# Transposes of the norm stage on TensorE, plain Wq loads, own tokens first, squares of the attention stage on VectorE, eight token units moved into feed forward

### Which function is being tuned?

```python
xn = layernorm(x)                                    # x: (4, 4096, 1024) f32
# attention: 8 heads of 256, keys and values through a latent of 64
q = xn @ Wq.T;  lat = xn @ Wkv_down.T                # (.., 2048), (.., 64)
k = lat @ Wk_up.T;  v = lat @ Wv_up.T
attn_out = (softmax(q @ k.T / 16) @ v) @ Wo.T
# feed forward, each operand of each product quantized in blocks of 16:
#   scale = max(|block|) / 6, values rounded to the FP4 grid 0, .5, 1, 1.5, 2, 3, 4, 6
h   = silu(Q(xn) @ Q(w_gate).T) * (Q(xn) @ Q(w_up).T)     # 2816 wide
ffn = Q(h) @ Q(w_down).T
out = x + attn_out + ffn
```

### What was edited?

In the norm stage GpSimd writes the normalized tile, TensorE transposes it by `ident` into PSUM, and ScalarE evicts it. Wq, Wk_up and Wkv_down are loaded as f32 by the sync queue and cast to bf16 by GpSimd. The pairs are taken in order, so that the eight own tiles' pairs come first, and queries follow their chunk and `Wab`. Of the 16 units of tokens 4 stay in the norm stage, 4 lie in the attention stage, and 8 lie in the feed forward, one behind each of the first eight tiles. In the attention stage VectorE squares. `gate_up` waits for the units of Wg and Wu only, and `down` for those of Wd.

```diff
-X_LATER = [t for t in range(16) if t % 2 == 1]
+X_NOW = [2, 6, 10, 14]
+X_ATT = [0, 1, 3, 4]
+X_FFN = [5, 7, 8, 9, 11, 12, 13, 15]
+UNITS = [("x", t, 0, D) for t in X_NOW]
+KA = len(UNITS)
+UNITS += [("x", t, 0, D) for t in X_ATT]
+UNITS += [("g", i, 0, D) for i in range(22)] + [("u", i, 0, D) for i in range(22)]
+K_GU = len(UNITS)
+UNITS += [("d", i, c0, cl) for i in range(8) for c0, cl in HGR]
+KF = len(UNITS)
+for _t in range(16):
+    UNITS += [("h", _t, c0, cl) for c0, cl in HGR]
+    if _t < len(X_FFN):
+        UNITS.append(("x", X_FFN[_t], 0, D))
...
         @blk.gpsimd
...
-            for j in range(4):
-                e.dma_start(out=Wq_b[:, 4 * j:4 * j + 4, :], in_=Wq_view[:, 4 * j:4 * j + 4, :]).then_inc(d_wqj[j], 16)
+            for p in range(16):
+                e.wait_ge(s_rs, p + 1)
+                for a in range(2):
+                    t = 2 * p + a
+                    if t >= 4:
+                        e.wait_ge(s_tr, t - 3)
+                    e.tensor_scalar(out=xnb[t % 4][:, :], in0=xr[p % 3][:, a, :], scalar1=rstd[:, t:t + 1],
+                                    scalar2=nmr[:, t:t + 1], op0=ALU.mult, op1=ALU.add).then_inc(s_apply, 1)
...
+                if p in (2, 4, 6, 8):
+                    j = (p - 2) // 2
+                    e.wait_ge(d_wqj[j % 2], 16 * (j // 2 + 1))
...
+                    for c in range(4):
+                        op = e.tensor_copy(out=Wq_b[:, c, :], in_=Wq_f[j % 2][:, c, :])
+                    op.then_inc(s_wc, 1)
...
-                    e.tensor_tensor(out=Mb[k % 2][:, 0:cl], in0=win[k % 3][:, 0:cl], in1=win[k % 3][:, 0:cl],
-                                    op=ALU.mult).then_inc(s_m, 1)
...
         @blk.tensor
...
+            def transposes(p):
+                for t in (2 * p, 2 * p + 1):
+                    e.wait_ge(s_apply, t + 1)
+                    if t >= 2:
+                        e.wait_ge(s_trev, t - 1)
+                    for c in range(KC):
+                        mm = e.transpose(psT[:, (t % 2) * 1024 + c * 128:(t % 2) * 1024 + (c + 1) * 128],
+                                         xnb[t % 4][:, c * 128:(c + 1) * 128], ident[:, :])
+                    mm.then_inc(s_tr, 1)
...
-            e.wait_ge(d_qo[0], 16 * ((NQO + 1) // 2))
-            e.wait_ge(d_qo[1], 16 * (NQO // 2))
+            for k in (K_GU - 2, K_GU - 1):
+                e.wait_ge(out_of(k)[1], out_of(k)[2] + 16)
             for t in range(16):
                 gate_up(t)
-                if t == 0:
+                if t == 1:
                     e.wait_ge(s_ev, 16)
+                    for k in (KF - 2, KF - 1):
+                        e.wait_ge(out_of(k)[1], out_of(k)[2] + 16)
                 if t >= 1:
                     down(t - 1)
...
         @blk.scalar
...
+            def evict_t(p):
+                for t in (2 * p, 2 * p + 1):
+                    e.wait_ge(s_tr, t + 1)
+                    e.activation(out=xnT[:, :, t * 128:(t + 1) * 128],
+                                 in_=psT[:, (t % 2) * 1024:(t % 2 + 1) * 1024].rearrange("p (c n) -> p c n", c=KC),
+                                 func=AF.Identity).then_inc(s_trev, 1)
...
         @blk.vector
...
+            def to_grid(k):
...
                 v.scalar_tensor_tensor(out=s3, in0=s3, scalar=SHRINK,
                                        in1=rcp[:, 0:NB].unsqueeze(2).broadcast_to([128, NB, 16]),
                                        op0=ALU.mult, op1=ALU.mult).then_inc(s_w, 1)
+                if KA <= k < KF:
+                    v.wait_ge(s_w, k + 1)
+                    v.tensor_tensor(out=Mb[k % 2][:, 0:F], in0=win[k % 3][:, 0:F], in1=win[k % 3][:, 0:F],
+                                    op=ALU.mult).then_inc(s_mv2, 1)
...
+            for k in range(KF, NU):
+                kind, t, g0, _ = UNITS[k]
+                if kind == "h":
...
+                else:
+                    load_normal(k)
+                to_grid(k)
+                if k > KF:
+                    from_grid(k - 1)
+                if kind == "h" and g0 == 0 and t >= 2:
+                    add(t - 2)
```

More of the change, by code:

```diff
@@ L33, with att_units, loads_before, queries_after @@
 VO_AT = [3, 4, 5, 6]
[L36 to L47, removed]
-X_LATER = [t for t in range(16) if t % 2 == 1]
+X_NOW = [2, 6, 10, 14]
[12 more added lines that the diff above has]
+        UNITS.append(("x", X_FFN[_t], 0, D))
+NU = len(UNITS)
+UNIT_OF = {u[:3]: k for k, u in enumerate(UNITS)}
+def att_units(it):
+    n = KF - KA
+    return range(KA + n * it // 16, KA + n * (it + 1) // 16)
+def loads_before(k):
+    return sum(1 for m in range(k % 3, k, 3) if m >= KA and UNITS[m][0] != "h")
+def queries_after(ci):
+    return [(j, ci - 1 - j) for j in range(4) if 0 <= ci - 1 - j < 4]
 def event(it):
@@ L136, in build_program @@
[L136 to L139, removed]
+    st = [at(f"st{i}", [128, 2, 2, 6], F32, R4 + 26624 + 96 * i) for i in range(2)]
+    mv = at("mv", [128, 32, 2], F32, R4 + 26816)
+    sd = at("sd", [128, 32], F32, R4 + 27072)
+    km = at("km", [128, 8], F32, R4 + 27200)
+    qm = at("qm", [128, 8], F32, R4 + 27232)
+    kmx = at("kmx", [128, 1], F32, R4 + 27264)
@@ L146, in build_program @@
[L146 to L153, removed]
+    xqT = [at(f"xqT{i}", [128, KC, 128], BF16, R4 + 30720 - 2048 * i) for i in range(2)]
@@ new lines, in build_program @@
+    const = at("const", [128, 168], F32, R4 + 30720)
+    ident = at("ident", [128, 128], BF16, R4 + 31392)
+    sel = at("sel", [128, 32], BF16, R4 + 31648)
+    selk = at("selk", [128, 128], BF16, R4 + 31712)
+    ones = at("ones", [128, 128], F32, R4 + 31968)
+    R5 = R4 + 32768
+    eps = at("eps", [128, 1], F32, R5)
+    negB = at("negB", [128, 8], F32, R5 + 32)
+    rstd = at("rstd", [128, 32], F32, R5 + 64)
+    nmr = at("nmr", [128, 32], F32, R5 + 192)
+    bm = at("bm", [128, 64], F32, R5 + 320)
@@ L155, in build_program @@
+    scl = [at(f"scl{i}", [128, 64], F32, R5 + 576 + 256 * i) for i in range(2)]
+    rcp = at("rcp", [128, 64], F32, R5 + 1088)
+    rs = at("rs", [128, 2, 8], F32, R5 + 1344)
+    rrs = at("rrs", [128, 2, 8], F32, R5 + 1408)
     psS = [es.enter_context(nc.psum_tensor(f"psS{i}", [128, 1024], F32)) for i in range(3)]
     psC = es.enter_context(nc.psum_tensor("psC", [128, 1024], F32))
+    psT = psS[1].bitcast(BF16)
     d_const, d_wkv, d_wku, d_wvu = [sem(n) for n in ("d_const", "d_wkv", "d_wku", "d_wvu")]
@@ L183, in build_program, with unit_rows, out_of, mains @@
     WoT_view = WoT.rearrange("(c p) d -> p c d", p=128)
[L186 to L193, removed]
+    def unit_rows(k):
+        kind, i, c0, cl = UNITS[k]
         src = {"x": x_tok, "g": Wg, "u": Wu, "d": Wd}[kind]
         return src[i * 128:(i + 1) * 128, c0:c0 + cl]
-    def units_by(it):
-        return (NU * (it + 1)) // 16
+    def out_of(k):
+        if k < KF:
+            return wqo[k % 2], d_qo[k % 2], 16 * (k // 2)
+        return hqo[(k - KF) % 3], d_ho[(k - KF) % 3], 16 * ((k - KF) // 3)
+    def mains(ci):
+        first = sum(1 + len(queries_after(c)) for c in range(ci))
+        return range(first, first + 1 + len(queries_after(ci)))
+    N_MAIN = 8 + 16
     with nc.Block() as blk:
@@ L204, in _ @@
         def _(e):
[L205 to L227, removed]
+            def load_x(p):
                 if p >= 3:
                     e.wait_ge(s_apply, 2 * (p - 2))
[L230 to L253, removed]
@@ L254, in _ @@
-            for w, u in enumerate(units):
-                kind, i, c0, cl = u
-                if kind == "x":
[L257 to L266, removed]
+                    e.wait_ge(s_xin, sum(1 for t in X_NOW if t < 2 * (p - 2)))
@@ new lines, in load_x, with load_wq, load, put @@
+                e.dma_start(out=xr[p % 3][:, :, :], in_=xr_view[:, p, :, :]).then_inc(d_x[p % 3], 16)
+            def load_wq(j):
+                if j >= 2:
+                    e.wait_ge(s_wc, j + 1)
+                e.dma_start(out=Wq_f[j % 2][:, :, :], in_=Wq_view[:, 4 * j:4 * j + 4, :]).then_inc(d_wqj[j % 2], 16)
+            def load(k):
+                e.wait_ge(s_qo, k - 2)
+                e.dma_start(out=win[k % 3][:, 0:UNITS[k][3]], in_=unit_rows(k)).then_inc(d_win[k % 3], 16)
+            def put(k):
+                kind, i, c0, cl = UNITS[k]
+                e.wait_ge(s_qo, k + 1)
+                buf, done, _ = out_of(k)
+                if kind == "x":
+                    e.dma_start(out=xq_scr[i * 128:(i + 1) * 128, :], in_=buf[:, :]).then_inc(done, 16)
+                    return
+                if kind == "g":
+                    dst = WgT[:, :, i * 128:(i + 1) * 128]
+                elif kind == "u":
+                    dst = WuT[:, :, i * 128:(i + 1) * 128]
+                elif kind == "d":
@@ L277, in _ @@
[L277 to L281, removed]
-            e.wait_ge(s_av, 256)
[L283 to L287, removed]
-                    e.dma_start(out=hqT[t % 2][:, c0 // 128:(c0 + cl) // 128, :], in_=hqo[g][:, 0:cl],
```

(199 more changed lines are left out.)

370 lines of the change are left out of this document (121 added, 249 removed).

### Where does the old version spend its time?

The page is one execution under the profiler, slowest core; times in us unless marked ns, Lnnn a source line. Parts: engine busy times, 40 slices in busy tenths (PEclk is TensorE's granted clock), DMA queues, the critical chain, the costliest instruction groups (busy, mean ns, idle before and its releaser), DMA issues.

```text
span 1432.0 us, 18196 instructions; the slowest of 8 cores (1421.5 to 1432.0 us)
## 1 busy us (share of the span) xinstructions
PE 993.8 (69%) x5764; PEld 411.6 (29%) x5818; DVE 1148.9 (80%) x1259; ACT 701.9 (49%) x772; POOL 307.4 (21%) x239
## 2 busy tenths in 40 slices
PE   0013286745767556775567576489999999999993
PEld 0001032212222112221122222144444444444441
DVE  5377727899999999999999999588778888688872
ACT  2134457957969668895679887121122211222210
POOL 2000012234344443443444434400000000000000
PEclk9966698978989889898889898799999999999997
DMA  9977529123333333333333333212222322223321
GB/s 182 179 188 179 143 57 195 68 74 96 94 92 96 89 96 96 97 96 80 92 101 91 86 98 97 63 49 65 65 58 58 85 79 58 65 58 70 72 72 43
DMA packets 204765, 133.26 MB, mean 93 GB/s; under 512 B 179584, under 2 KB 179584, under 8 KB 204672
## 3 DMA queue, kind: packets, MB, share of 16 engines
q1 hardware_dynamic: 187088, 101.74, 28.8%
q0 software_dynamic: 17584, 30.35, 9.3%
HBM read 86.58 MB, written 12.71 MB: 69 GB/s over the span
## 4 chain that ended last, share of the span: by engine, by line
DVE 38%; PE 34%; issue 16%; DMA 4%; SPq 3%; ACT 3%; DVEq 1%; ACTq 0%; POOL 0%; POOLq 0%
DVE win L720 14%; PE psC L553 10%; PE psS L534 9%; PE psS L537 9%; DVE bm L700 7%; DVE win L718 6%; DVE rcp L706 3%; SPq L212 3%; DMA xr<-x_tok 2%; PE psC L547 2%; PE psS L441 2%; DVE st L783 1%; DVE scl L703 1%; DMA Wvu_b<-Wvu 1%; ACT P L662 1%
## 5 line engine op out<-in xcount | busy, mean ns | idle before, releaser
L662 ACT ACTIVATE P<-psS,negB 128x1024 bf16<-128x1024 f32 x512 | 518.1, 1158 | 154.2 <-PE psS L477 153.9
L503 PE MATMUL psC<-P,latN 128*64 128x512 bf16 x2048 | 287.9, 402 | 225.1 <-DVE sraw L838 139.9
L360 POOL TENSOR_TENSOR Mb<-win 128x1024 bf16<-128x1024 f32 (+1 forms) x76 | 196.5, 2585 | 373.4 <-DVE win L708 373.4
L681 ACT ACTIVATE gs<-psS 128x512 f32<-128x512 f32 x96 | 54.0, 562 | 367.5 <-PE psS L537 332.0
L503 PEld LDWEIGHTS psC<-P,latN 128*64 128x64 bf16 x2048 | 116.9, 113 | 397.5 <-issue 360.9
L720 DVE SCALAR_TENSOR_TENSOR win<-Mb,win 128x1024 f32<-128x1024 bf16 (+1 forms) x84 | 210.1, 2501 | 8.7
L534 PE MATMUL psS<-WgT,xqT 128*128 128x512 bf16 (+1 forms) x754 | 167.9, 363 | 22.4 <-DMA xqT<-xq_scr 18.2
L537 PE MATMUL psS<-WuT,xqT 128*128 128x512 bf16 (+1 forms) x752 | 166.9, 362 | 0.8
L475 PE MATMUL psS<-qT,latT 64*128 64x512 bf16 x512 | 158.6, 390 | 11.2 <-ACT P L662 7.4
L477 PE MATMUL psS<-qT,latT 64*128 64x512 bf16 x512 | 162.0, 398 | 0.0
L553 PE MATMUL psC<-WdT,hqT 128*128 128x512 bf16 x689 | 153.7, 379 | 0.8
(11 more groups left out here) (79 smaller groups left out, 853.2 us busy)
## 6 DMA issues: line engine op xcount, KB each, us to landing
xr<-x_tok SPq DMA_DIRECT2D x16, 1024.0 KB, 7.0
win<-Wg SPq DMA_DIRECT2D x22, 512.0 KB, 3.8
win<-Wu SPq DMA_DIRECT2D x22, 512.0 KB, 3.9
win<-Wd SPq DMA_DIRECT2D x16, 512.0 KB, 3.8
xo<-x_tok POOLq DMA_DIRECT2D x16, 512.0 KB, 3.5
o_out<-xo POOLq DMA_DIRECT2D x16, 512.0 KB, 4.8
Wq_b<-Wq POOLq DMA_DIRECT2D x4, 1024.0 KB, 42.4
xq_scr<-wqo SPq DMA_DIRECT2D x16, 256.0 KB, 2.5
```

The lines of the kernel that those rows point to most:

```text
L360: e.tensor_tensor(out=Mb[k % 2][:, 0:cl], in0=win[k % 3][:, 0:cl], in1=win[k % 3][:, 0:cl], op=ALU.mult).then_inc(s_m, 1)
L503: mm = e.matmul(psC[a * 64:(a + 1) * 64, n * 512:(n + 1) * 512], latN[:, w0:w0 + 64], P[(2 * g + a) % 4][:, c * 512:(c + 1) * 512], start= ...
L662: e.activation(out=P[(2 * g + a) % 4][:, :], in_=psS[ev % 3][:, :], func=AF.Exp, bias=negB[:, h:h + 1], scale=SCALE).then_inc(s_exp, 1)
```

### What were the times without the change?

| | |
|---|---|
| time, median of 3 | 1432.94 us |
| profiled execution / span of its slowest core | 1433.53 / 1432.0 us |
| busy in the span: PE, DVE, ACT, POOL | 993.8, 1148.9, 701.9, 307.4 us |
| first step of `context` on the chain that ended last | 228.43 us |
| `context` on PE (L503): idle before it, for the eviction `sraw` by DVE | 139.9 us |
| last unit of the attention stage on that chain (L720, DVE) | from 903.95 us |
| feed forward's first matmul on that chain (L534, PE) | from 917.74 us |
| quantization steps on DVE, mean of one: L700, L706, L708, L718, L720, L722 | 1180, 535, 1200, 1193, 2501, 1328 ns |
| x loaded: 16 issues of 1024 KB, issue to landing | 7.0 us |
| Wq loaded: 4 issues of 1024 KB (as bf16), issue to landing | 42.4 us |

### What did the forecast say?

The prediction took DMA to bound the norm stage first, VectorE the attention stage, and VectorE to be 77% busy in the feed forward: 1433 - 60 - 55 - 12 + 18 = 1324 us; it predicted 1322 us, range 1280 to 1362.

### What happened to the run time?

Run time went down by 2.5%.

The change takes the kernel from 1432.72 to 1396.43 us, a ratio of 0.9748 (95% interval 0.9729 to 0.9767): 2.5% faster, where 1322 us was forecast. The profiled execution's slowest core (core 6, as before) spans 1393.8 us.

The account below looks back on a forecast made before the run.

Parts of the forecast that it names:

- 165 instead of 228 us: Norm stage: the forecast start of `context`, with 60 us saved.
- Norm stage, 60 forecast: Norm stage: without DMA transposes and casting loads, `context` was to begin at 165 instead of 228 us, 60 us saved.
- about 140 us by DMA's rate, or 133 us by GpSimd, and a head and tail of 25: Norm stage: 26 MB at 187 GB/s, or GpSimd's 32 normalizations and 18 casts at most 2.67 us each, plus head and tail.
- Feed forward, 18 lost by forecast: Feed forward: a token unit adds about 8 us to VectorE in each of eight tiles, 18 us lost.
- 32 to 33 us against 30.7: Feed forward: VectorE's forecast need for a tile with a token unit and gaps, against the tile's 30.7 us before.
- Hand-over, 12 forecast: Before the feed forward: starting `gate_up` early was to save 12 us of the hole at 906 to 917 us.
- the early start of `gate_up` removes most of the hole: Hand-over to the feed forward: most of the hole at 906 to 917 us was to go, 12 us.
- Attention stage, 55 forecast: Attention stage, bound by VectorE: units of about 8.45 instead of 8.71 us, and 72 units instead of 76, 55 us saved.
- 37 forecast: Attention stage: four fewer units on VectorE were to save 37 us.
- 17 us forecast: Attention stage: squares moved from GpSimd to VectorE were to shorten units to about 8.45 us, 17 us over 64 full units.
- not to 8.45: Attention stage: forecast unit time, from 8.71 us, with L720 falling from 2.73 to about 1.2 and the square adding about 1.2.

### Why the forecast direction was right and its size wrong

The main cause of the measured gain, 1432.72 to 1396.43 us: VectorE begins the attention stage 26.2 us earlier, and has four units fewer there, and the feed forward gives back 33.8 us of it. Two parts of the change carry the earlier start. With Wq loaded by four casting DMAs at the start again, and nothing else undone, it came 19.9 us later (16 in the median of the cores) and the kernel took 1418.7 us. With the sixteen token units placed as before and nothing else undone, the norm stage grew by 52.8 us, to 248.7, and the kernel took 1451.3 us, slower than before the change, when that stage took 222.1 us. So without the move of the units the other parts of the change lengthen the norm stage. The forecast gave the move no share in that stage: that the direction came right is in part luck. In the other two stages the move nearly cancels: with the units placed as before, the attention stage took 36.1 us more and the feed forward 33.6 less. The squares on VectorE are worth 5 us: with them back on GpSimd the kernel took 1401.3 us. The transposes on TensorE, the normalization on GpSimd and the order of the pairs were not undone singly, so what each is worth is not shown.

The forecast was a gain of 109 us, and 36 came. Its own sums are loose by 2 or 3 us (1324 was added up and 1322 forecast; 165 instead of 228 us is 63 and not 60), which does not matter here. The four pieces, on the profiled spans:

- **Norm stage, 60 forecast, 26.2 measured** (34.7 by the start of `context`, 193.8 instead of 228.4 us). The step "about 140 us by DMA's rate, or 133 us by GpSimd, and a head and tail of 25" failed: it took the stage to be as long as its busiest resource and put the waits of the engines for each other at nothing. DMA did stop being the bound (0.51 busy between 50 and 100 us), and GpSimd's normalization took 1.21 us, not 2.67; with its casts its work was 58 us. But a pair of tiles goes through ScalarE's square root, VectorE's scale, GpSimd, TensorE and ScalarE in turn, and GpSimd waited 81.7 us for VectorE's scales, as VectorE waited 35.3 us for the square roots. One of these waits was undone with a gain. TensorE and ScalarE take turns: most groups of eight matmuls wait 0.9 us for the square of the group before, because the change put each norm matmul ahead of the next group. With it put behind, as before the change, TensorE's waits for squares fell from 18.8 to 5.0 us, the first unit came 16.0 us earlier (12 in the median of the cores) and the kernel took 1383.9 us. That is a third to a half of the missing 34; the rest is not settled. A wait that looked as costly was not: taking the scales ahead of the unit's return from the grid, which had waited 18.1 us for ScalarE, left the time at 1397.0 us, since that wait only fell to 9.8 us and the wait for the square root, behind the chunk in ScalarE's order, grew from 35.3 to 41.5. The last 6 us, VectorE's wait for its first unit from HBM, are seen in the trace and were not tried. TensorE's granted clock, 0.69 in the mean between 50 and 100 us where it was 0.86 before, may have a part in the rest; nothing was run on it.
- **Feed forward, 18 lost by forecast, 33.8 measured.** The mechanism was right: with a unit, a tile is held by VectorE, which takes 33.6 us, where TensorE needs 30.2. The size was off, the forecast had 32 to 33 us against 30.7: each of the third to eighth units cost 3.4 us, and the first two about 6.5 us each (66.3 us from the first product to that of the third tile, against 53.3: these two tiles took 26.6 us each before, less than the later ones, so a unit overflows them by more). A unit costs what overflows the few us in which VectorE idles per tile, and nothing of it is made up later: spread over tiles 0 to 12, the eight units left the time at 1398.7 us, but with units of half as many columns, the growth from the first product to that of the tenth tile fell from 32.8 to 7.3 us and the kernel to 1369 us (half of these tokens' quantization was left out in that run).
- **Hand-over, 12 forecast, none measured.** The step "the early start of `gate_up` removes most of the hole" failed in the sync queue. TensorE's wait for the Wd units is gone, but the transpose that loads the first tile's operand is issued behind their last stores, at 841.4 us, and TensorE idles 19.4 us, against 18.2 before. This rests on the trace; issuing that load earlier was not tried.
- **Attention stage, 55 forecast, 46.4 measured.** Four units fewer gave 36.1 us, by the run that put them back (37 forecast). The squares gave 5 to 7 of the 17 us forecast (with them back on GpSimd, 5 us of the time and 6.9 us of the stage), and 3.4 us are not assigned. The term that was mis-sized is the square on VectorE: the operation that had waited for GpSimd got 1.50 us shorter, as forecast, but the unit went from 8.71 to 8.60 us and not to 8.45, so the square cost 1.39 us by difference, its own 1.23 and gaps, and not 1.2. Once a round GpSimd's division still holds VectorE up, by 0.85 us where it was looked at. The division ends at 489.68 us, and VectorE's square, begun at 488.68, lasts 1.08 us from there, nearly its usual 1.23.

The Trainium skill, page "SBUF — State Buffer", section "SBUF: two separate sides", states that VectorE's operations with two SBUF inputs and GpSimd's operations that read SBUF share one pair of ports under an exclusive lock, so that the later one waits for the whole of the other. The trace agrees, by that 2.08 us of the square beside the division and by the 2.73 us that an operation of 1.23 us took beside GpSimd's square before. By that rule moving a square from GpSimd to VectorE replaces a wait by the work itself; here 1.50 us of waiting went and 1.39 us of work with its gaps came.

### What carries over to other kernels?

When work moves from one engine's stage to another's, cost it against the idle time that recurs in each period of the receiving stage: what overflows is paid every time, and here spreading did not win it back, but halving the piece did. Cost it in the stage that it leaves, too: here that was the larger part. When a stage loses its DMA bound, do not price it by its busiest engine alone: look for the in-order engine whose next small operation (here a square root) stands behind a long chunk, and keep a dependent matmul one group behind its producer. An earlier wait on the engine gained nothing here, as the load that it needs stood behind the old wait's stores in the issuing queue.

### What did the runs show of the hardware?

GpSimd's tensor_scalar from f32 to bf16 of 128x1024 took 1.21 us and its cast 1.15 us, against 2.67 us for the tensor_tensor beside a busy VectorE, which made a poor price for the former. Part of such a time can be waiting: in the kernel before, GpSimd's division of 128x512 took 1.15 us at 919.59 us, with VectorE idle, and 2.13 or 2.14 us in 13 of 16 rounds, beside VectorE's operations. Four casting loads of 2 MB of f32 each, issued together at the start, held up 1 MB loads of x on another queue by 20 us; as plain loads, issued one by one between those of x, which together moved 233 GB/s in the first 50 us, they did not. Whether the cast or the order did it is not shown.
